# VectorE's rotations and kept v behind the maximum in each round of a cross-attention and expert kernel

## The diff under test

In VectorE's list for a round, the four calls of `rotate` and the call of `keep_v` stand behind `maxima(p)` instead of at the head of the round; all else keeps its order.

```diff
@@ -1065,26 +1065,26 @@
                 p = r + AHEAD
                 if t == 1 and batch(n - 3):
                     residual(n - 3)
+                if h == 2 and group(g - 2) and g - 2 < NG - 1:
+                    route_onehot(g - 2)
+                if h == (3 if g - 2 < NG - 1 else 0) and group(g - 2):
+                    route_place(g - 2)
+                if t == 0 and batch(n + 1):
+                    split_maxima(n + 1)
+                if t == 1 and batch(n - 2):
+                    normalise(n - 2)
+                if 0 <= p < PAIRS:
+                    maxima(p)
                 if h == 0 and group(g + 1, 1):
                     rotate(g + 1, 1, 1)
                 if h == 2 and group(g + 2, 1):
                     rotate(g + 2, 0, 0)
-                if h == 2 and group(g - 2) and g - 2 < NG - 1:
-                    route_onehot(g - 2)
-                if h == (3 if g - 2 < NG - 1 else 0) and group(g - 2):
-                    route_place(g - 2)
                 if h == 4 and group(g + 2, 1):
                     rotate(g + 2, 0, 1)
                 if h == 6 and group(g + 2, 1):
                     rotate(g + 2, 1, 0)
                 if h == 7 and group(g + 2, 1):
                     keep_v(g + 2)
-                if t == 0 and batch(n + 1):
-                    split_maxima(n + 1)
-                if t == 1 and batch(n - 2):
-                    normalise(n - 2)
-                if 0 <= p < PAIRS:
-                    maxima(p)
                 if h == 0 and group(g + 2, 1):
                     variance_x(g + 2)
                 if h == 1 and group(g - 2) and g - 2 < NG - 1:
```

## The computation

```python
x = x + xattn(layernorm(x), ctx, ctx)      # 16 heads of 8, rotary on q and k, causal softmax, Wo
x = x + ffn(layernorm(x))                  # 8 experts, each token through two of them

# xattn
q = rotary(q @ Wq.T + bq, 1250); k = rotary(k @ Wk.T + bk, 1250); v = v @ Wv.T + bv
scores = einsum('bhqd,bhkd->bhqk', qh, kh) * dh ** -0.5 - causal * 1e7
out = einsum('bhqk,bhkd->bhqd', softmax(scores), vh) @ Wo.T + bo

# ffn
h = mod(x_flat[:, :2].sum(axis=1).astype(int32), 8); sel = [h, (h + 1) % 8]
y = sum over the two experts of 0.5 * (maximum(x_flat @ W1e + b1e, 0) @ W2e + b2e)
```

## Where the time went without the edit

| | |
|---|---|
| median of 3 runs | 387.95 us (387.71 to 390.38) |
| the profiled execution's own time | 388.05 us |
| its span | 386.2 us |
| mean granted clock of TensorE | 0.987 |
| PE busy | 356.7 us (92%) |
| DVE busy | 269.6 us (70%) |
| ACT busy | 177.2 us (46%) |
| POOL busy | 147.2 us (38%) |

### Its profile

The page is one execution under the profiler, slowest core; times in us unless marked ns, Lnnn a source line. Parts: engine busy times, 40 slices in busy tenths (PEclk is TensorE's granted clock), DMA queues, the critical chain, the costliest instruction groups (busy, mean ns, idle before and its releaser), DMA issues.

```text
span 386.2 us, 10564 instructions
## 1 busy us (share of the span) xinstructions
PE 356.7 (92%) x3621; PEld 250.5 (65%) x3621; DVE 269.6 (70%) x746; ACT 177.2 (46%) x432; POOL 147.2 (38%) x211
## 2 busy tenths in 40 slices
PE   6797999999999999999999899968999999999991
PEld 2333445544545455454445489958899999999990
DVE  5775777887888878877768776656765656656650
ACT  6525545565554655545455553242243433433420
POOL 5324131145435453442413314646243433434432
PEclk9999999999999999999999999989999999999996
DMA  7353330424214221120101211213332111111100
GB/s 240 120 147 106 100 96 29 130 85 146 91 57 150 87 76 67 44 71 30 59 5 42 71 36 57 82 40 95 99 102 64 56 49 57 48 42 60 44 12 1
DMA packets 27860, 28.91 MB, mean 75 GB/s; under 512 B 6033, under 2 KB 21654, under 8 KB 27808
## 3 DMA queue, kind: packets, MB, share of 16 engines
q1 hardware_dynamic: 24880, 21.58, 18.4%
q0 software_dynamic: 2784, 6.32, 4.7%
q10 hardware_dynamic: 144, 0.33, 0.4%
HBM read 16.26 MB, written 7.95 MB: 63 GB/s over the span
## 4 chain that ended last, share of the span: by engine, by line
PE 72%; DVE 15%; issue 3%; ACT 3%; POOL 2%; DMA 1%; DVEq 1%; POOLq 0%
PE ps_s L691 16%; PE ps_s L861 16%; PE ps_t L874 15%; DVE nmax L1011 8%; PE ps_o L739 6%; PE ps_a L660 4%; PE ps_s L697 3%; PE ps_t L710 2%; PE ps_tt L758 2%; PE ps_a L667 2%; DMA xin<-in_x 1%; PE ps_m L750 1%; PE ps_m L772 1%; DVE rt L951 1%; DVE kbuf L1210 1%
## 5 line engine op out<-in xcount | busy, mean ns | idle before, releaser
L557 ACT ACTIVATE ex<-ps_t 128x1024 f32<-128x1024 f32 x64 | 65.5, 1024 | 84.4 <-PE ps_t L722 84.4
L1011 DVE TENSOR_REDUCE nmax<-ps_s 128x8 f32<-128x1024 f32 x62 | 75.8, 1222 | 27.6 <-PE ps_s L697 26.9
L861 PE MATMUL ps_s<-xn,kbuf 128*128 128x128 f32 x624 | 78.9, 280 | 2.0 <-DVE kbuf L1199 1.7
L861 PEld LDWEIGHTS ps_s<-xn,kbuf 128*128 128x128 f32 x624 | 74.4, 195 | 3.5 <-DVE kbuf L1199 2.7
L691 PE MATMUL ps_s<-kbuf,natq 32*128 32x512 f32 x248 | 69.9, 639 | 6.7 <-DVE nmax L1011 5.9
L874 PE MATMUL ps_t<-w,kbuf 128*128 x624 | 76.0, 275 | 0.0
L874 PEld LDWEIGHTS ps_t<-w,kbuf 128*128 128x128 f32 x624 | 73.0, 192 | 0.0
L710 PE MATMUL ps_t<-qblk,natk 32*128 32x512 f32 x256 | 72.1, 639 | 0.6 <-ACT ex L557 0.6
L615 ACT ACTIVATE kbuf<-ps_s,kbuf 128x128 f32<-128x128 f32 x156 | 44.6, 368 | 28.9 <-PE ps_s L861 28.9
L504 POOL DMA_INDIRECT out<-qblk x39 | 45.9, 1177 | 20.6 <-issue 20.6
L1210 DVE TENSOR_SCALAR kbuf<-ps_s,kbuf 128x128 f32<-128x128 f32 x156 | 43.8, 343 | 5.8 <-PE ps_s L861 4.2
(11 more groups left out here) (143 smaller groups left out, 466.9 us busy)
## 6 DMA issues: line engine op xcount, KB each, us to landing
qblk<-rows SPq DMA_DIRECT2D x39, 128.5 KB, 2.1
w<-in_L_ffn_W SPq DMA_DIRECT2D x8, 512.0 KB
xin<-in_x SPq DMA_DIRECT2D x8, 256.0 KB, 4.1
cT<-in_ctxT SPq DMA_DIRECT2D x8, 256.0 KB, 3.0
kbuf<-natk SPq DMA_DIRECT2D x32, 64.0 KB, 3.2
qblk<-natq SPq DMA_DIRECT2D x32, 64.0 KB, 2.2
rows<-cols SPq DMA_DIRECT2D x9, 128.5 KB, 2.6
nmr<-nmt SPq DMA_DIRECT2D x64, 4.0 KB
```

Of the source, the lines that this page charges most:

```text
L557: nc.scalar.activation(ex[:, r % EXB], ps_t[:].rearrange("p b (h l) -> p (b h) l", h=HQ), ACT.Exp, scale=SCALE).then_inc(exp_done, 1)
L861: i = mm(ps_s[:, e, c * P:(c + 1) * P], w1s[j % 2][:, e, c * P:(c + 1) * P], xtT[j % 2], start=True, stop=True)
L1011: nc.vector.tensor_reduce(nmax[m % 2][:, half * 2 * HQ:(half + 1) * 2 * HQ], bank[:].rearrange("p b (h l) -> p (b h) l", h=HQ), AX.X, ALU. ...
```

## A guess before measuring

TensorE waiting for VectorE to empty ps_a was taken to set the pace: 22.5 us in six groups, about 4 in the first pass, 2 and 1 in rounds 2 and 0, less 2 or 3; 388 + 27 = 415 us, range 407 to 422.

## Measured

Slower: a run takes 8.4% more time than it did.

| | before | after |
|---|---|---|
| median of 4 runs each | 389.16 us (387.71 to 390.44) | 421.83 us (420.95 to 422.50) |
| ratio, 95% interval | | 1.084 (1.0814 to 1.0866) |
| span of the profiled execution | 386.2 us | 419.5 us |
| mean granted clock of TensorE | 0.987 | 0.960 |

What follows compares the result with a forecast made beforehand.

Steps and rivals of the forecast that it cites:

- rounds 4, 6 and 7 in six groups: TensorE's pieces wait for ps_a behind the moved rotation or kept v, delaying the next scores: 22.5 us together.
- the rounds ahead of round 0 (the first pass): In the first pass, where the scores only begin, the move was to cost about 4 us.
- rounds 0 and 2: Round 2: ranks wait for the rotation, maximum gains part back, 2 us; round 0: rotation may push next maximum, 1 us.
- swallowed by waits that are there: Some 2 or 3 us of the cost should vanish in waits that TensorE has already.
- The opposite case: Earlier split and maximum set TensorE's pace, ps_a pieces fit into existing waits: 386 us; no chance of its own given.
- The move gives the maximum nothing in these rounds: Rounds 4, 6, 7: the maximum already idles for its scores (over 0.5 us after the rotation starts), so moving gains nothing.
- The price per group, 3.75 us forecast: Later scores in each of six groups: 1.15 us in round 4, 1.2 in round 6, 1.4 in round 7.

## Afterwards

### Why the prediction held, and which terms of it were off

**Forecast 415 us in a range of 407 to 422, slower; measured 421.83 us.** The direction and the main mechanism hold. That the time lies inside the range is luck: it is 0.2 us from the upper end, and two of the four runs lie above it. One term was far too small and one had no ground, and terms that were too large made up for part of that. By the steps between maxima in the traces:

| term | forecast, us | measured, us |
|---|---|---|
| rounds 4, 6 and 7 in six groups | 22.5 | 20.0 |
| the rounds ahead of round 0 (the first pass) | about 4 | 11.3 |
| rounds 0 and 2 | 3 | 0.8 |
| swallowed by waits that are there | -2 or -3 | 0 |
| start of the kernel, expert tiles | 0 | 1.2 |
| sum | 27 | 33.3 of span |

The 1.2 us of the last term are not the change's: start and expert tiles differ as much between kernels that have nothing changed there. The median of the kernel before is also 1.2 us above the 388 from which the forecast started.

**The main cause** is TensorE waiting for VectorE to empty one PSUM bank: 25.9 of the 33.3 us, 20.8 over the six groups that still have rotations and 5.1 ahead of round 0. The low clock that these waits bring on ahead of round 0 is another 6.2 us. At the end of rounds 4, 6 and 7 of each group TensorE has a piece (the x transposes, the v projection, the last q projection) that writes the bank ps_a, and that bank is emptied by a rotation or the kept v of the same round. Before, VectorE did so while TensorE was still at the scores. Behind the maximum it does so while TensorE stands in front of that piece, and the next scores stand behind it in TensorE's list. The step from one maximum to the next grew from 2.95 to 4.00 us behind round 4, from 3.41 to 4.44 behind round 6 and from 3.11 to 4.34 behind round 7. With VectorE's order left as the change made it, and only two of TensorE's pieces issued later, once the bank was free, the kernel fell from 421.8 to 404.4 us: 10.1 of these 17.4 us over the groups, where the steps behind rounds 6 and 7 went to 3.13 and 2.89 us, and 7.2 ahead of round 0. The opposite case, that an earlier maximum sets TensorE's pace and the kernel takes 386 us, showed in one round only, round 2.

**"The move gives the maximum nothing in these rounds": held.** With the kept v alone moved, the step behind round 7 is 4.34 us and no other step differs from before; 399.5 us in all. With the rotation of round 4 alone moved, the step behind round 4 is 4.0 us in all six groups and the others there are those of before. Round 6 was not moved by itself; its 1.03 us is read from the whole change.

**The price per group, 3.75 us forecast: 3.3 us measured.** Round 4 was put at 1.15, round 6 at 1.2 and round 7 at 1.4 us; they are 1.05, 1.03 and 1.23. VectorE's next operation starts about 0.1 us before the recorded end of the maximum (maximum 166.23 to 167.46, rotation at 167.37), which the sum left out; and the piece started 0.05 us behind the end of the kept v (179.59 to 179.64), where the sum had 0.1.

**Round 2, 2 us forecast; round 0, 1 us: together 0.8 us.** The 0.8 us are read from the steps in the trace; with only these two rotations moved the median was 391.3 us instead of 389.1 (ratio 1.0039), and the 1.4 us between the two stand in no trace. In round 2 the maximum gains 0.94 us and the ranks of the routing, which use the same bank, lose 1.09. The gain was larger than the rotation's own 0.74 us, and the rows show why: before, a comparison of the routing took 0.89 us beside an addition on GpSimd; after, GpSimd's addition comes later, and the comparison took 0.30. The forecast did not have this, and no run tests it by itself.

**"2 or 3 us swallowed by waits that TensorE has already": failed.** Nothing was swallowed: from round 0 to round 48 the change costs 20.8 us, the plain sum of its parts. In the steps of the other rounds nothing is made up. A reading of the rows, not a tested cause: the idle time that TensorE has in later rounds is itself a wait for maxima of scores that it writes, so a delay of the scores moves that idle time along and doesn't shrink it.

**The first pass, "about 4 us": the step that failed most; it is 11.3 us.** The first pass are the rounds ahead of round 0, in which TensorE writes the first scores and the pieces for group 1, and has no transposed scores and no v to weigh. The forecast counted waits only. They are 5.1 us. The other 6.2 us are TensorE's clock. With the x transposes waiting 2.1 us for VectorE it was busy 0.91 of 3 us; after 1.5 us more of full work (23.0 to 24.5) the granted clock fell from 1.00 to 0.50, its lower level of 1.2 GHz, and stayed there for 17 us (to 41.6), in which the score matmuls of a round took 2.08 us instead of 1.13. In the trace of before TensorE was busy 2.36 of 3 us in the same window, and 1.83 of 3 us from 29 to 32, and kept its clock; the forecast did not ask what further idling would do to the clock there. In the later groups the same wait is 0.85 us long, and the clock is at 1.00 from 55 to 235 us. Five idle matmuls put into the waits kept the clock at 1.00 and took the kernel from 421.8 to 414.9 us with every wait left in place. With the first pass left in the old order the kernel took 410.5 us.

The Trainium skill, "TensorE: Matmul & The Clock Gate", section "What's actually happening", puts it as "the default state is throttled, and activity releases the throttle." The traces here agree that activity decides: 0.50 behind the wait, 1.00 through the same rounds with the five matmuls.

**Where the first pass's clock comes back** was only seen, not tested: it is at 1.00 again at the end of TensorE's round 0, the first with transposed scores (at about 41.6 us after the change, and at about 38.9 us with only the rotation of round 4 moved); the weighing of v starts only two rounds later. One of four executions with only the rotation of round 4 moved has the time (396.6 us) and the mean clock (0.985) of a kernel that kept its clock; why is open.

### What to carry to other kernels

When an operation is moved behind another on one engine, look on the other engines for what in the same round waits for its buffer, and what stands in order behind that; an operation that sits in another's wait costs nothing there and its full length when it follows it. Where one bank is handed back and forth, its consumer's place in the order is set by the producer's next piece. And in a stretch where TensorE is thinly loaded, price a new wait twice: by its length, and by what the stretch costs at the lower clock.

### What the runs showed of the hardware

One wait of 2.1 us in a thinly loaded stretch brought 17 us at half of TensorE's clock, at a price of 6 to 8 us: with the whole change, and with only the rotation of round 4 moved in three of four executions (of which one was traced, the others go by their times and mean clocks). A wait of 1.73 us in the last step ahead of round 0, with only the kept v moved, left the clock at 1.00. Useless matmuls in the waits were cheaper than idling (414.9 against 421.8 us).

Work alone did not bring the clock back at once. With only the rotation of round 4 moved, TensorE's records cover all 12 us from 26 to 38 us, and the granted clock is 0.50 throughout.

VectorE's comparison of two SBUF tensors (the routing, 128x136 elements) took 0.89 us before and 0.30 us after. The timelines of before show what it ran beside: VectorE's comparison started while GpSimd's addition was running, and ended just behind its end at 157.89.

```profile
157.16 0.89 DVE L951 TENSOR_TENSOR rt<-rt,row_consts 128x136 f32<-128x136 f32 x1
```

```profile
156.62 1.27 POOL L441 TENSOR_TENSOR xb<-xin,row_consts 128x512 f32<-128x512 f32 x1
```

After the change the comparison starts at 186.18 and GpSimd's addition only at 187.31, and the two no longer meet. With two of TensorE's pieces issued later they met again, by another comparison, which took 1.13 us instead of 0.36 beside the same addition:

```profile
171.83 1.13 DVE L962 TENSOR_TENSOR rt<-rt,row_consts 128x192 f32<-128x192 f32 x1
```

```profile
171.48 1.26 POOL L441 TENSOR_TENSOR xb<-xin,row_consts 128x512 f32<-128x512 f32 x1
```

The Trainium skill, "SBUF — State Buffer", section "Who interferes with whom", says that a VectorE instruction with two SBUF inputs contends with a GpSimd instruction that reads SBUF. These two pairs agree with it: in both, VectorE's operation ends within 0.25 us of the end of GpSimd's. A third overlap shows no such cost: after the change the comparison at 186.18 runs beside a GpSimd operation on 128x4 elements (186.05, 1.04 us) and takes its 0.30 us.

```profile
186.05 1.04 POOL L416 TENSOR_TENSOR lnb<-lnb,half 128x4 f32<-128x4 f32 x1
186.18 0.30 DVE L951 TENSOR_TENSOR rt<-rt,row_consts 128x136 f32<-128x136 f32 x1
```

The overlap with GpSimd's addition also fits the step behind round 1 in the kernel with two pieces of TensorE later: it is 3.62 us in the groups where the comparison took 1.13 us, and 3.10 us in group 1, which has no routing yet.
